# Two graph layers on eight cores: attention tiles at fixed chunks, rows on ScalarE, and one unsplit fp32 step

## The diff under test

Three things change. The attention tiles go to chunks 1, 5, 9, 13 and 17 of each block from block 4 on (1, 5, 9 and 13 of the last), as long as their rows exist; this gives five tiles per block in blocks 4 to 11 and four from block 12 on, 72 in all with seven left behind, where before 70 were spread evenly, about 4.4 per block, and nine left. The normalised rows are made by ScalarE from PSUM, one chunk later, as `rstd * z + row_shift`, for all blocks but the last; the order of the tail follows. And in the chunks of the first three blocks with four steps, the fourth step isn't split: TensorE multiplies the raw fp32 chunk by the fp32 `h_sum` in one matmul, so casts and subtractions there cover three steps instead of four. Besides, `unpack` is a `tensor_scalar` with a scalar per partition instead of a `tensor_tensor` with a broadcast operand.

```diff
+def has_whole_step(g):
+    return g < FIRST_CHUNKS and steps_of(chunk(g)[1]) == CH
 def parts_of(g):
-    return [(g * SUBS + i, range(i * SUB, min((i + 1) * SUB, steps_of(chunk(g)[1])))) for i in range(SUBS)]
+    end = CH - 1 if has_whole_step(g) else steps_of(chunk(g)[1])
+    return [(g * SUBS + i, range(i * SUB, min((i + 1) * SUB, end))) for i in range(SUBS)]
...
 def layer2_slots():
-    lo, hi, n = place(FIRST + 1, 0), place(NB - 1, 16), STEPS - 9
-    slots = {}
-    for b in range(n):
-        g = lo + (hi - lo) * b // (n - 1)
-        slots[g] = b
-    return slots, n
+    slots, b = {}, 0
+    for k in range(FIRST + 1, NB):
+        for c in (1, 5, 9, 13, 17) if k < NB - 1 else (1, 5, 9, 13):
+            if b < TPB * (k - 1):
+                slots[place(k, c)] = b
+                b += 1
+    return slots, b
...
# TensorE, contract(g), ahead of the parts
+                if has_whole_step(g):
+                    pe.wait_ge(adj_loaded[g % RAW], 16 * (g // RAW + 1))
+                    pe.wait_ge(h_summed, c + 1)
+                    s = CH - 1
+                    nc.tensor.matmul(acc, h_sum[:, c % H_SUMS, s * D:(s + 1) * D], raw[:, g % RAW, s * w:(s + 1) * w],
+                                     start=c == 0, stop=False).then_inc(whole_step_contracted, 1)
...
             attend(L2_REST)
-            attend(L2_REST + 1)
             z_rows(NB - 1)
-            for b in range(L2_REST + 2, STEPS):
+            for b in range(L2_REST + 1, STEPS):
                 attend(b)
...
# VectorE, scores(batch)
+                if batch < batch_of(NB - 1):
+                    nc.vector.scalar_tensor_tensor(out=row_shift[:, 0:n], in0=mv[:, 0:n, 0], scalar=-1.0, in1=rstd[:, 0:n],
+                                                   op0=ALU.mult, op1=ALU.mult).then_inc(row_shifts_made, 1)
...
-                nc.vector.tensor_tensor(unpacked[:, b % PROBS, :], packed[:, b // BITS, 0:MASK_WORDS],
-                                        bit_of[:, b % BITS:b % BITS + 1].to_broadcast([P, MASK_WORDS]), ALU.bitwise_and).then_inc(mask_unpacked, 1)
+                nc.vector.tensor_scalar(unpacked[:, b % PROBS, :], packed[:, b // BITS, 0:MASK_WORDS],
+                                        bit_of[:, b % BITS:b % BITS + 1], None, ALU.bitwise_and).then_inc(mask_unpacked, 1)
...
-                if g == CHUNKS - 3:
-                    weigh(L2_REST)
+                if g >= CHUNKS - 2:
+                    weigh(L2_REST + g - (CHUNKS - 2))
             k = NB - 1
-            weigh(L2_REST + 1)
             residual(k)
             weigh(L2_REST + 2)
             row_stats(k)
+            scores(batch_of(k))
+            last_rows()
             weigh(L2_REST + 3)
-            scores(batch_of(k))
-            rows(k)
-            weigh(L2_REST + 4)
             ab_columns(batch_of(k))
-            for b in range(L2_REST + 5, STEPS):
+            for b in range(L2_REST + 4, STEPS):
                 weigh(b)
...
# ScalarE
+            def rows(k):
+                act.wait_ge(row_shifts_made, batch_of(k) + 1)
...
+                for t in range(tiles_of(k)):
+                    bank, at = z_of(k, t)
+                    m = tile_slot(k) + t
+                    last = nc.scalar.activation(x1[:, (k * TPB + t) % RING, :], bank[:, at:at + D], ACT.Identity, bias=row_shift[:, m:m + 1],
+                                                scale=rstd[:, m:m + 1])
+                last.then_inc(rows_made, 1)
```

More of the change, by code:

```diff
@@ L74 @@
 FIRST_CHUNKS = FIRST * NCH
+WHOLE_STEPS = FIRST * (NCH - 1)
 assert LAST_STEPS % SUB == 1 and LAST_ROWS <= COPY and BITS == 2 * CH and OWN_ROWS <= FIRST * IB and OWN <= FIRST_TILES and LAST_W == 2 * P + LAST_ROWS
@@ L126, in layer2_slots @@
 def layer2_slots():
-    lo, hi, n = place(FIRST + 1, 0), place(NB - 1, 16), STEPS - 9
-    slots = {}
-    for b in range(n):
-        g = lo + (hi - lo) * b // (n - 1)
-        assert g >= place(min(b // TPB + 2, NB - 1) if b >= FIRST_TILES else FIRST + 1, 0) and g not in slots
-        slots[g] = b
-    return slots, n
+    slots, b = {}, 0
[5 more added lines that the diff above has]
+    return slots, b
 SLOTS, L2_REST = layer2_slots()
@@ L201, in two_graph_layers @@
         rstd = sb("rstd", [P, FIRST_TILES])
+        row_shift = sb("row_shift", [P, FIRST_TILES])
         ts = sb("ts", [P, FIRST_TILES, 2])
@@ L244, in two_graph_layers @@
         part_contracted = sem("part_contracted")
+        whole_step_contracted = sem("whole_step_contracted")
         x_loaded = [sem(f"x_loaded{i}") for i in range(XT)]
@@ L252, in two_graph_layers @@
         rstd_made = sem("rstd_made")
+        row_shifts_made = sem("row_shifts_made")
         scores_made = sem("scores_made")
@@ L331, in load_chunk @@
                         sp.wait_ge(mask_made, g - RAW + 1)
+                        sp.wait_ge(whole_step_contracted, min(g - RAW + 1, WHOLE_STEPS))
                 n = steps_of(c) * width_of(k)
@@ L465, in contract @@
                         mine = adj_hi[:, b, i * w:(i + 1) * w]
-                        nc.tensor.matmul(acc, h_hi[:, t, :], mine, start=t == 0, stop=False)
+                        nc.tensor.matmul(acc, h_hi[:, t, :], mine, start=t == 0 and not has_whole_step(g), stop=False)
                         nc.tensor.matmul(acc, h_lo[:, t, :], mine, start=False, stop=False)
@@ L569, in h_add @@
                     dve.wait_ge(h_lo_made, g - H_SUMS + 1)
+                    dve.wait_ge(whole_step_contracted, FIRST * (g - H_SUMS + 1))
                 nc.vector.tensor_tensor(h_sum[:, g % H_SUMS, 0:n * D].rearrange("p (t d) -> p t d", d=D),
@@ L664, in scores @@
                 dve.wait_ge(deviations, batch + 1)
+                if batch > 0:
+                    dve.wait_ge(rows_made, blocks_of(batch - 1)[-1] + 1)
                 nc.vector.reciprocal(rstd[:, 0:n], std[:, 0:n]).then_inc(rstd_made, 1)
                 dve.wait_ge(rstd_made, batch + 1)
+                if batch < batch_of(NB - 1):
+                    nc.vector.scalar_tensor_tensor(out=row_shift[:, 0:n], in0=mv[:, 0:n, 0], scalar=-1.0, in1=rstd[:, 0:n],
+                                                   op0=ALU.mult, op1=ALU.mult).then_inc(row_shifts_made, 1)
                 for k in blocks_of(batch):
@@ L676, in scores, with last_rows @@
                 last.then_inc(scores_made, 1)
[L678 to L684, removed]
+            def last_rows():
+                k = NB - 1
+                dve.wait_ge(step_contracted, TPB * (k + 1) - RING)
                 for t in range(tiles_of(k)):
@@ L774, in _ @@
                         scores(0)
-                    if 12 <= c < 12 + FIRST:
-                        rows(c - 12)
                     if c == 13:
                         own_scores()
-                    if c == 15:
+                    if c == 16:
                         own_rows()
@@ L791, in _ @@
                         scores(batch_of(k - 1))
-                        rows(k - 1)
                     if c == 15:
@@ L921, in deviation @@
                 nc.scalar.activation(std[:, 0:n], mv[:, 0:n, 1], ACT.Sqrt, bias=eps_col[:, 0:1]).then_inc(deviations, 1)
+            def rows(k):
+                act.wait_ge(row_shifts_made, batch_of(k) + 1)
+                act.wait_ge(scores_made, batch_of(k) + 1)
+                if k == 0:
+                    act.wait_ge(h_product, NCH)
+                if TPB * (k + 1) > RING:
+                    act.wait_ge(step_contracted, TPB * (k + 1) - RING)
+                for t in range(tiles_of(k)):
[4 more added lines that the diff above has]
+                last.then_inc(rows_made, 1)
             def columns(batch):
@@ L967, in _ @@
                         deviation(0)
+                    if 13 <= c < 13 + FIRST:
+                        rows(c - 13)
                     if c == 15:
@@ L976, in _ @@
                         deviation(batch_of(k - 1))
+                    if c == 12:
+                        rows(k - 1)
                     if c == 14:
```

## What the kernel has to compute

```python
# layer 0
h = item_feat @ W_item.T + b_item
x = layernorm(x + relu(adj @ h + x @ W_user.T + b_user))
# layer 1: graph attention over the same adj (10000 x 10000)
Wh = x @ W
e = leaky_relu(Wh @ a[:128] + (Wh @ a[128:]).T, 0.2)
att = softmax(where(adj > 0, e, -9e15), axis=1)
out = layernorm(x + elu(att @ Wh))
```

## Where the time went without the edit

| what | before |
|---|---|
| time, median of three runs | 1374.12 us (1373.92 to 1374.7) |
| the profiled execution's own time | 1375.87 us |
| its span on the slowest core, core 4 | 1374.2 us |
| spans of the eight cores | 1363.2 to 1374.2 us |
| TensorE (matmul) busy | 1310.1 us, 95% |
| VectorE busy | 1215.8 us, 88% |
| ScalarE busy | 992.4 us, 72% |
| GpSimd busy | 162.6 us, 12% |
| moved by DMA | 416.81 MB, mean 303 GB/s |
| chain of waits | PE 66%, ACT 12%, DMA 8%, DVE 8%, issue 5% |

### Profiler output for the unedited kernel

The page is one execution under the profiler, slowest core; times in us unless marked ns, Lnnn a source line. Parts: engine busy times, 40 slices in busy tenths (PEclk is TensorE's granted clock), DMA queues, the critical chain, the costliest instruction groups (busy, mean ns, idle before and its releaser), DMA issues.

```text
span 1374.2 us, 16130 instructions; the slowest of 8 cores (1363.2 to 1374.2 us)
## 1 busy us (share of the span) xinstructions
PE 1310.1 (95%) x5566; PEld 1001.9 (73%) x5566; DVE 1215.8 (88%) x1522; ACT 992.4 (72%) x1138; POOL 162.6 (12%) x127
## 2 busy tenths in 40 slices
PE   5999999989999999999999999999999999999985
PEld 5766765757777777767777777777777777777872
DVE  4999999899888989879989888988999888999876
ACT  5999998677767767667767676767777767677653
POOL 1111111030210201010102010102020210102010
PEclk9999999999999999999999999999999999999998
DMA  8999999989999999999999999999999999999830
GB/s 256 315 305 325 314 316 279 336 291 325 324 327 306 334 320 329 314 298 308 334 322 313 330 305 328 328 325 301 336 320 335 310 334 295 336 320 331 255 133 20
DMA packets 65746, 416.81 MB, mean 303 GB/s; under 512 B 7454, under 2 KB 9600, under 8 KB 19456
## 3 DMA queue, kind: packets, MB, share of 16 engines
q1 hardware_dynamic: 65664, 415.78, 93.5%
HBM read 415.11 MB, written 0.64 MB: 303 GB/s over the span
## 4 chain that ended last, share of the span: by engine, by line
PE 66%; ACT 12%; DMA 8%; DVE 8%; issue 5%; SPq 1%; DVEq 0%; ACTq 0%
PE bank L471 17%; PE bank L466 17%; PE bank L467 17%; PE bank L518 12%; DMA area_r<-in_adj 8%; ACT adj_hi L892 7%; ACT mask_out L899 4%; DVE adj_lo L588 4%; DVE prob L736 2%; PE bank L502 1%; PE bank L490 1%; DVE area_x L688 1%; ACT h_hi L881 1%; DVE unpacked L720 0%; SPq L359 0%
## 5 line engine op out<-in xcount | busy, mean ns | idle before, releaser
L892 ACT CAST adj_hi<-area_r 128x1024 fp32r<-128x1024 f32 (+2 forms) x800 | 792.4, 1018 | 341.6 <-PE bank L471 208.1
L588 DVE TENSOR_TENSOR adj_lo<-area_r,adj_hi 128x1024 fp32r<-128x1024 f32 (+1 forms) x780 | 927.0, 1227 | 124.2 <-ACT adj_hi L892 109.5
L466 PE MATMUL bank<-adj_hi,h_hi 128*128 128x512 f32 (+1 forms) x1560 | 624.3, 401 | 5.4 <-ACT adj_hi L892 4.9
L467 PE MATMUL bank<-adj_hi,h_lo 128*128 128x512 f32 (+1 forms) x1560 | 599.9, 385 | 0.0
L471 PE MATMUL bank<-adj_lo,h_hi 128*128 128x512 f32 (+1 forms) x1560 | 480.7, 389 | 12.5 <-DVE adj_lo L588 10.4
L471 PEld LDWEIGHTS bank<-adj_lo,h_hi 128*128 128x128 f32 x1560 | 285.2, 188 | 93.9 <-DVE adj_lo L588 40.2
L466 PEld LDWEIGHTS bank<-adj_hi,h_hi 128*128 128x128 f32 x1560 | 293.7, 188 | 72.9 <-ACT adj_hi L892 14.8
L467 PEld LDWEIGHTS bank<-adj_hi,h_lo 128*128 128x128 f32 x1560 | 293.8, 188 | 58.3 <-issue 3.8
L428 POOL TENSOR_TENSOR x_acc<-x_acc,area_x 128x128 f32<-128x128 f32 (+1 forms) x79 | 124.8, 1579 | 1004.5 <-DVE area_x L688 999.5
L518 PE MATMUL bank<-prob,area_x 128*128 128x512 f32 (+2 forms) x474 | 184.3, 526 | 18.2 <-DVE prob L736 17.9
L518 PEld LDWEIGHTS bank<-prob,area_x 128*128 128x128 f32 (+1 forms) x474 | 87.8, 192 | 110.2 <-issue 107.5
(11 more groups left out here) (83 smaller groups left out, 287.4 us busy)
## 6 DMA issues: line engine op xcount, KB each, us to landing
area_r<-in_adj SPq DMA_DIRECT2D x361, 1024.0 KB, 8.5
area_r<-in_adj SPq DMA_DIRECT2D x19, 768.0 KB, 7.1
area_r<-in_adj_end SPq DMA_DIRECT2D x19, 544.0 KB, 4.8
area_x<-in_item_t SPq DMA_DIRECT2D x19, 256.0 KB, 9.9
x_t<-in_x_t SPq DMA_DIRECT2D x19, 256.0 KB, 9.5
area_r<-in_adj_end SPq DMA_DIRECT2D x1, 408.0 KB, 3.0
out<-area_r SPq DMA_DIRECT2D x1, 320.0 KB
out<-area_r SPq DMA_DIRECT2D x1, 256.0 KB
```

Source lines behind the costliest of these rows:

```text
L466: nc.tensor.matmul(acc, h_hi[:, t, :], mine, start=t == 0, stop=False)
L467: nc.tensor.matmul(acc, h_lo[:, t, :], mine, start=False, stop=False)
L588: nc.vector.tensor_tensor(low[rows, b, 0:n], raw[rows, g % RAW, lo:lo + n], adj_hi[rows, b, 0:n].bitcast(F32), ALU.subtract).then_inc(lo_m ...
L892: nc.scalar.copy(adj_hi[:, b, 0:n], raw[:, g % RAW, lo:lo + n]).then_inc(hi_made, 1)
```

## On the chip

The edit saved 1.4% of the run time.

The changed kernel takes 1356.09 us (median of four runs, 1355.65 to 1358.6) against 1374.02 us for the kernel before (four runs, 1371.7 to 1374.7): a ratio of 0.9864 with a 95% interval of 0.9847 to 0.988, or 18 us less. The forecast was 1359 us. Comparisons here and in the experiments are of fast runs: for the first four experiments two of twelve executions of the kernel before, of 4345 and 6289 us, are left out, which puts its median at 1368.87 instead of 1369.08 us.

What follows compares the result with a forecast made beforehand. ScalarE was taken to bound the own stage, with the DMA as limit afterwards. Savings of 8 us (own stage), 3 (first epilogue), 2 (other blocks) and 2 (tail) sum to 15 us: 1374 becomes 1359 us, range 1347 to 1370.

Steps and rivals of the forecast that it cites:

- The own stage: First 60 chunks: the unsplit step relieves ScalarE, the DMA becomes the limit, 325 instead of 313 GB/s, saving 8 us.
- The first epilogue: Behind the own stage, VectorE is full; twelve row tiles leave it for ScalarE, saving 3 us.
- The other blocks: DMA already at 0.99 to 1.00, TensorE full; tiles that no longer meet epilogue work smooth the flow, saving 2 us.
- The strongest way to slower: TensorE fills the own stage; blocks 4 to 11 cost 1.3 us each, unreturned later: 1380 us; slower by over 0.2%: 0.04.
- The tail: After the last chunk: seven tiles instead of nine, 2.2 us each, part of that returning ahead of it; saves 2 us.

Runs made afterwards that it cites:

- the first four experiments: Kernel before with unsplit step alone, 1359.13 us, or tail alone, 1364.28 us; changed kernel with rows back on VectorE, 1343.03 us, or tiles spread evenly, 1346.36 us.
- the whole change on the second chip: The changed kernel itself, run again beside the three kernels with rows, tiles or both put back, against the kernel before at 1374.24 us: 1357.10 us, ratio 0.9878.

## Looking back

### Why the prediction was right, and where it was not

The main cause of the 18 us is two parts of the change. The unsplit fourth step of the own chunks, alone on the kernel before, takes 9.4 us off (ratio 0.9931); two more attention tiles ahead of the tail and its new order, alone, take 4.4 us off (0.9968). Together with the new unpack operation and with nothing else of the change, the kernel stands at 0.9902 (0.9882 to 0.9922), 13.4 us below before; the product of the two ratios is 0.9899. So the unpack operation, which wasn't tried alone, adds nothing that can be told from noise. Tiles on fixed chunks and rows on ScalarE add 3.8 us between them; the whole change took 17.1 us off on that chip.

**The own stage: right as far as the runs show it, and near in size.** The prediction read ScalarE as the limit of the first 60 chunks, because it was busy 60.00 of 60 us, and gave the unsplit step 8 us. With it alone the first relu started 8.5 us earlier, while ScalarE fell from 172.85 to 160.87 us of a stretch of 175 and the DMA rose from 318 to 328 GB/s. For the whole change the first pair of traces has 5.6 us, 2.4 us less than forecast. The sum took the DMA at 313 GB/s before, while its row has 310; with 310 the same working gives 10 us. VectorE was relieved by the same edit, and no run held its work while ScalarE's fell, so that ScalarE and not VectorE was the limit is read from the rows (60.00 against 58.58 of 60 us) and not shown by a run. That the DMA is the limit now isn't shown either: its share is 0.99 to 1.00, and TensorE is busy 58.84 and 59.53 of 60 us.

**The first epilogue: the number fits, the cause only in part.** Twelve row tiles leaving VectorE there were put at 3 us, and block 3 went from 67.5 to 64.5 us. But on one chip the rows by themselves are worth 2.4 us there with tiles on fixed chunks (66.7 against 64.3 us) and 1.0 us with tiles spread evenly (65.9 against 64.9), and with rows and tiles both as before it was at 65.9 us, already below 67.5. So a part came with the rest of the change. Over the whole kernel the rows are worth 8.1 us with evenly spread tiles and cost 4.6 us with tiles on fixed chunks.

**The other blocks: the net was right by luck (2 us forecast, 1.9 measured), the reading behind it was not.** It counted tiles at different places as a smoother flow of the DMA and gave their number no price. TensorE's tiles have one. In blocks 4 to 11 of the whole change, with five tiles each, a block takes 528.2 / 8 = 66.0 us; in blocks 12 to 18, with four, 446.5 / 7 = 63.8 us. A tile holds TensorE for 1.93 us from its first matmul to the next matmul behind it. The two stages differ a little by themselves (65.5 and 64.9 us per block in the kernel before, with about 4.4 tiles in both), so the cleaner test is to move tiles with all else kept: with the tiles spread evenly again, 36 instead of 40 in blocks 4 to 11 and 32 instead of 28 in blocks 12 to 18, the first became 6.3 us shorter (521.9 against 528.2) and the second 5.9 us longer (452.4 against 446.5), about 1.5 us per tile. The waits in blocks 4 to 11 say the same, before (core 4, 308 to 834 us) and then after (core 2, 300 to 830 us); the columns are the total, the number and the longest:

```profile
ACT adj_hi L892 <- PE bank L471: 95.9, 143, 4.7
ACT adj_hi L892 <- DMA area_r<-in_adj: 60.4, 66, 2.3
DVE adj_lo L588 <- ACT adj_hi L892: 51.5, 62, 2.7
...
PE bank L518 <- DVE prob L736: 6.6, 5, 2.7
```

```profile
ACT adj_hi L905 <- PE bank L488: 139.6, 191, 2.9
DVE adj_lo L605 <- ACT adj_hi L905: 56.0, 72, 2.7
...
ACT adj_hi L905 <- DMA area_r<-in_adj: 4.6, 7, 1.4
```

ScalarE's waits for data fall from 60.4 to 4.6 us and those for TensorE to free a buffer rise from 95.9 to 139.6 us: in these dense blocks the DMA is ahead, and TensorE sets the pace. In blocks 12 to 18 that is less clear: in the whole change on the second chip (core 1, 830 to 1260 us) ScalarE still waited 44.4 us for data, against 70.4 us for TensorE. The 6.6 us in which TensorE waited for `prob` are gone. So two terms were folded into the forecast's 2 us: stalls taken away, and five more tiles in blocks 4 to 11 (40 against 35) paid at about 1.9 us each. Even so the dense blocks lost only 3.8 us, not 10: the waits for `prob` there fell from 5.9 to 0.7 us (mean of the cores). The lighter ones (28 tiles against 31) gained 5.7 us.

**The strongest way to slower was half right.** It said that TensorE is the limit there and that the dense blocks cost 1.3 us each. They cost 0.5 us each (3.8 / 8). It was wrong that the later blocks don't return it, and that TensorE fills the own stage before anything is won: it is at 59.53 of 60 us there, and the stage is 5.6 us shorter.

**What it didn't see: rows and tiles are two remedies for one stall.** It counted them as terms to add. On one chip either alone takes 8 us off, the pair 3.8 us. The stall is TensorE's wait for `prob`, 9.5 us per core in blocks 4 to 18 with neither, 2.2 to 2.4 us with one and 2.0 us with both. What the pair then loses against one alone is not a stall of this kind. Against the same kernel with the rows back on VectorE, 4.6 us faster, the rows on ScalarE lengthen blocks 4 to 11 by 3.0 us, blocks 12 to 18 by 0.7, the last block by 1.6 and the own stage by 0.8 us, and shorten block 3 by 2.1 us (means of the cores); in the trace of the whole change each block's tile at chunk 13 starts 0.18 us late and runs 0.08 us longer, which is 0.26 us per block, or 2.1 us of the 3.0. What makes that tile late, and the rest of the loss, stays open. Whether rows on ScalarE cost something of this kind with evenly spread tiles too wasn't looked at.

**The tail: the term that was mis-sized.** The forecast took two tiles at 2.2 us, returned half of it, and wrote 2 us. The tail itself fell by 5.3 us (two tiles of 2.2 us, and waits for VectorE of 1.28 instead of 1.73 us), and the last block by 2.7 us, which wasn't in the sum. With the tail changed and neither rows nor tile places, they were 4.7 and 3.2 us shorter than in a kernel with the old tail on the same chip, and the blocks ahead gave 4.3 us back; the net was 4.4 us, where the forecast had 2. In the whole change that return is hidden in the blocks' gain.

**The total is closer than its terms.** The sum was 15 us and 18 us were measured. By stages the tail and the last block gave 8.0 us where the sum had 2 (its 4.4 for two tiles, less what returns ahead), and the own stage 5.6 where it had 8. The two errors partly cancel, so that the forecast missed by only 3 us is in part luck.

### What to carry to other kernels

Where an engine is full in one stage (60.00 of 60 us) and the others have room, moving a quarter of its casts to an engine that does the same work less efficiently can pay: the fp32 matmul costs TensorE more than three fp32r ones, and the kernel still got 9.4 us faster. (The estimate: two attention tiles of 1250 fp32 columns took 4.43 us in the kernel before, so 512 columns about 0.9 us, against three matmuls of at most 0.235 us.) Two remedies for one stall aren't to be added: test them in all four combinations, since the second can cost more than what the first left (here the kernel with both is 4.3 to 4.6 us slower than with one). And measure stages between marks of the work itself (here each block's relu): moving four tiles out of a stage made it 6.3 us shorter, a difference that no share of busy time shows where TensorE reads 59.99 and 60.00 of 60 us.

### What the runs showed that was not expected

- A row's mean can hold time that costs nothing. The subtractions of 512 columns have a mean of 1056 ns in the own stage beside 1224 ns for 1024 columns, yet a pair of one of each takes 1.83 us in the timeline, not 2.28:

```profile
120.62 1.83 DVE L605 TENSOR_TENSOR adj_lo<-area_r,adj_hi 128x1024 fp32r<-128x1024 f32 x2 [0.21 <-ACT adj_hi L905]
...
123.89 1.83 DVE L605 TENSOR_TENSOR adj_lo<-area_r,adj_hi 128x1024 fp32r<-128x1024 f32 x2 [0.51 <-ACT adj_hi L905]
...
126.95 2.91 DVE L605 TENSOR_TENSOR adj_lo<-area_r,adj_hi 128x1024 fp32r<-128x1024 f32 x2
```

  (core 3 of the whole change on the second chip). The third pair took 2.91 us; GpSimd ran an operation of 2.00 us from 127.31 us, inside it. The two coincide; that one causes the other was only seen, not tested.
- The unpack as `tensor_scalar` on 313 words of uint32 takes 420 ns on average where `tensor_tensor` took 488 ns in the kernel before. The Trainium skill, in "VectorE: DVE Perf Modes", section "The perf-mode tier table (the rule you actually need)", has `tensor_scalar` on fp32 in SBUF at twice the rate of `tensor_tensor` (1227 against 2293 ns for 2048 elements). The trace here shows a gain of 14%, not of a half; words of this type and this odd length may not be what the table means, and no run here tells.
- The additions of rows on GpSimd took 1591 ns each with rows on VectorE in the kernel before and 901 ns in the whole change; with the rows alone put back they took 1358 ns. GpSimd has no share in the chain of waits; whether its operations slow VectorE beside them wasn't tested.
- Two chips differ by more than some of the effects: the same kernel before took 1368.87 and 1374.24 us, and the one with rows on VectorE 1343.03 and 1352.49 us. Their ratios to before, 0.9811 and 0.984, differ too, so ratios from different chips can't settle 4 us.
